# Routed experts: the routing weight of a token comes by DMA broadcast instead of a TensorE selection

## Chip, cores and metric

One core of one Trainium2 chip. The metric is device time in microseconds (us) of one execution, as the median of several runs. The engines are TensorE (PE, its weight loads PEld), VectorE (DVE), ScalarE (ACT), GpSimd (POOL) and SyncE (SP, which here only issues DMAs).

## What is computed

One decoder layer on 128 x 64 tokens of width 128: a sparse attention, then a fixed mixture of experts with gates, then a routed mixture of experts, each followed by a residual and a layer normalization. The change concerns the last of the three and the choice that feeds it:

```python
shared = jax.nn.silu(xf @ Sg) * (xf @ Su) @ Sd
probs = jax.nn.softmax(xf @ Wr, axis=-1)                  # 16 experts
topk_p, topk_i = jax.lax.top_k(probs, K)                  # K = 2
cw = jnp.zeros((T, n_exp)).at[jnp.arange(T)[:, None], topk_i].add(topk_p)
def step(acc, ew):
    wg, wu, wd, c = ew                                    # 64 hidden rows each
    y = jax.nn.silu(xf @ wg) * (xf @ wu) @ wd
    return (acc + y * c[:, None], None)
routed, _ = jax.lax.scan(step, jnp.zeros_like(xf), (Wg, Wu, Wd, cw.T))
```

All experts are computed for all tokens; `cw` is zero where an expert was not chosen.

## The kernel before

The kernel is three stages in sequence, `attention`, `gated_experts` and `routed_experts`, each with its own instruction streams for the engines, written by hand in program order; every engine runs its stream in that order and waits on semaphores. The tokens are cut into 16 chunks of 512 (`NCH`, `CW`).

`gated_experts` (stage 2) also does the routing of a chunk, spread over the places of the next chunk's units: logits (item "F rt"), softmax, top two and the table `cw` on VectorE, and the turn of `cw` into expert rows on TensorE (item "F cT", L872). To keep fp32 accuracy with bf16 matmuls, VectorE splits `cw` into three bf16 parts (`cw3`, L1085 to L1091); the 48 rows of a chunk are copied into `CWT`.

`routed_experts` (stage 3) works a chunk in nine units `j` (`U2`): eight hold two routed experts of 64 hidden rows each, so 128 rows, and the ninth (j = 8) is the shared expert. fp32 products are made of three fp32r matmuls (high x high, low x high, high x low; function `three`). For a unit:

- TensorE: three matmuls into `psgate`, three into `psup` (L1250 to L1252, `project`), then the three down matmuls of the unit three places back (`add`, `LAG2 = 3`), then one bf16 matmul (`spread`, L1264) of a 0/1 table `pick` with `CWT`, which puts the two experts' weights of each token on 64 rows each, in `psweight`.
- ScalarE: silu of `psgate` into `sg` (L1302), then the high part `hh` of the previous unit's result (L1309).
- VectorE: `tu = sg * psup` (L1353), `hg = tu * psweight` (L1356); for j = 8 one product without a weight (L1351). Then the low part `hl = hg - hh` of the previous unit (L1364).
- GpSimd: that low part for units 1, 4 and 7 (`POOL2`, L1228) instead of VectorE.

At the end of a chunk come the residual and the layer normalization of the chunk before: VectorE adds at j = 5 and takes mean and variance at j = 6 (L1369 to L1381), GpSimd makes `rstd` by a power and `shift` (L1232, L1234; in its stream after the work of j = 6), ScalarE scales at j = 8 (`x3s`, L1324), and SyncE, having waited for `x3_made`, stores the chunk with two DMAs (L1204). The lines of GpSimd that set this order:

```python
                    if j == 6 and finish:
                        pool.wait_ge(var_made, 2 * c)
                        pool.tensor_tensor(rstd[:], vare[:], k.minus_half[:, 0:TC, :], ALU.pow).then_inc(rstd_made, 1)
```

In SBUF, `sg` and `tu` have two buffers each and `hg` three; a silu waits until the unit two places back has its `hg` (`gated`).

Of the kernel before, what the change touches and what calls it, by code (L numbers as in the profile page):

```python
# [15 lines left out]
P = 128  # L16
# [673 lines left out]
def gated_experts(nc, k, ctx_w, itok, w_in, w_out, wr):  # L690

    with ExitStack() as ctx:
# [8 lines left out]

        X, XTh, XTl, ident, CWT = k.X, k.XTh, k.XTl, k.ident, k.CWT
# [3 lines left out]
        identb = sb("identb", [P, P], BF16)  # L706

# [19 lines left out]
        mx8 = sb("mx8b", [P, TC, 8])  # L727
        cw, cwr = sb("cw", [P, TC, E2]), sb("cwr", [P, TC, E2])
        cw3 = sb("cw3", [P, TC, 3, E2], BF16)

# [41 lines left out]
        @block.sync  # L772
        def _(sp):
            def load(c, par):
                for src, dst in ((ctx_w, wts), (itok, ids)):
                    for half in range(2):
                        rows = dst[L * half:L * half + L, par].rearrange("k (b s) -> k b s", b=BC)
                        sp.dma_start(rows, src[bass.ds(BC * c, BC)].rearrange("b k s -> k b s")
                                     ).then_inc(gates_loaded[par], 16)

            load(0, 0)
            load(1, 1)
            for n, (w, i) in enumerate(pieces):
# [6 lines left out]
            for pair in range((NCH - 2) // 2):  # L790
                sp.wait_ge(masked, E1 * (2 * pair + 1))
                load(2 * pair + 2, 0)
                sp.wait_ge(masked, E1 * (2 * pair + 2))
                load(2 * pair + 3, 1)

# [43 lines left out]
        def _(pe):  # L839
            pe.wait_ge(consts, 2)  # L840
            pe.wait_ge(spread_consts, 2)
            pe.wait_ge(loaded, 16)
            pe.wait_ge(w_lo, len(pieces))

            def body(c, par, scores, prepare, finish):
# [6 lines left out]
                def item(name):  # L852
# [63 lines left out]
        def _(act):  # L916
            for n, (w, i) in enumerate(pieces):
                act.wait_ge(staged[n % 4], 16 * (n // 4 + 1))
                act.copy((Wih, Woh)[w][:, PIECE * i:PIECE * (i + 1)], stage[:, n % 4]).then_inc(w_hi, 1)
            act.wait_ge(spread_consts, 2)  # L920

            def body(c, par, scores, prepare, finish):
# [20 lines left out]
                for u in range(U1):  # L943
# [27 lines left out]
                    if u == 15 and finish:  # L971
                        bank, done = copied("F cT")
                        act.copy(CWT[0:3 * E2, bass.ds((c - 1) * CW, CW)], bank[0:3 * E2]).then_inc(done, 1)

# [4 lines left out]
        def _(dve):  # L979
            own = Own(dve, own_v)  # L980
            tt, ts, stt = dve.tensor_tensor, dve.tensor_scalar, dve.scalar_tensor_tensor

            dve.memset(CWT[:], 0.0).then_inc(spread_consts, 1)
            dve.wait_ge(consts, 2)
            dve.tensor_copy(identb[:], ident[:]).then_inc(spread_consts, 1)
            for n, (w, i) in enumerate(pieces):
# [3 lines left out]
                   ).then_inc(w_lo, 1)  # L990
            dve.wait_ge(spread_consts, 2)

            def body(c, par, scores, prepare, finish):
# [38 lines left out]
                def step(u, place):  # L1032
# [48 lines left out]
                    elif at == (13, 2):  # L1081
                        own.settle()
                        own.add(stt(cw[:], pr1[:, :, 0:E2], -BIG, pr0[:, :, 0:E2], ALU.is_le, ALU.mult))
                        own.settle()
                        own.add(dve.tensor_copy(cw3[:, :, 0], cw[:]))  # L1085
                    elif at == (14, 0):
                        own.settle()
                        own.add(tt(cw3[:, :, 1], cw[:], cw3[:, :, 0], ALU.subtract))
                        own.add(tt(cwr[:], cw[:], cw3[:, :, 0], ALU.subtract))
                        own.settle()  # L1090
                        tt(cw3[:, :, 2], cwr[:], cw3[:, :, 1], ALU.subtract).then_inc(routed, 1)  # L1091

# [20 lines left out]
RING2 = 6  # L1113
POOL2 = (1, 4, 7)


def routed_experts(nc, k, w_gate, w_up, w_down, out):

    with ExitStack() as ctx:
# [8 lines left out]

        X, XTh, XTl, ident, CWT = k.X, k.XTh, k.XTl, k.ident, k.CWT
# [3 lines left out]
        pick = sb("pick3", [P, U2 - 1, 2, F2], BF16)  # L1133
        sg, tu, hg = sb("sg", [P, 2, CW]), sb("tu", [P, 2, CW]), sb("hg3", [P, 3, CW])

        stage = [t[:, n, 0:PIECE2 * P].rearrange("p (a q) -> p a q", a=PIECE2)
                 for t, m in ((hg, 3), (tu, 2), (sg, 2)) for n in range(m)]
        STAGES = len(stage)
# [52 lines left out]
        def _(sp):  # L1191
# [19 lines left out]
        def _(pool):  # L1211
            for par in range(2):
                pool.memset(x3s[:, par], 0.0).then_inc(stored[par], 32)
            pool.memset(pick[:], 0.0).then_inc(consts, 1)
            pool.wait_ge(consts, 1)
            for part in range(3):

                pool.affine_select(out=pick[:], in_=pick[:], compare_op=ALU.not_equal, fill=1.0, base=-E2 * part,
                                   pattern=[[-2, U2 - 1], [-1, 2], [0, F2]], channel_multiplier=1).then_inc(consts, 1)
                pool.wait_ge(consts, 2 + part)  # L1220
# [19 lines left out]
        def _(pe):  # L1240
            pe.wait_ge(consts, 4)
            pe.wait_ge(w_lo, len(pieces))

            def body(c, par, scores, finish):
# [9 lines left out]
                def project(j):  # L1254
# [76 lines left out]
        def _(dve):  # L1331
# [90 lines left out]
def program(nc, a, out):  # L1422
    with ExitStack() as ctx:
# [33 lines left out]
```

## Time and profile before

| | |
|---|---|
| median of 3 runs | 1464.19 us (1455.93 to 1466.03) |
| profiled execution, its time | 1465.24 us |
| profiled execution, span of its instructions | 1463.4 us |
| TensorE busy | 86% of the span |
| stage 3, first to last matmul | from 1110.7 us on, to 1454.5 us |

The profile is of one execution. Its span runs from the first to the last instruction, 1.8 us less than its time. Durations of matmuls overlap (they are pipelined), so what one costs is read from the distance between starts. "Idle before" a row names what ended the wait of its engine. A chunk is followed best from one `x3s` to the next.

### The profile page before, as it was taken

The page shows a single profiled execution, that of the slowest core. Times are in us where ns is not written, and L with a number is a line of the kernel's source. Part 1 is how long each engine was busy: PE and PEld are TensorE (multiplying, and loading weights), DVE is VectorE, ACT ScalarE, POOL GpSimd, SP SyncE. Part 2 cuts the span into 40 slices and gives each one's busy share as a digit, 9 for nine tenths or more (in the row PEclk, how much of TensorE's full clock was granted, in tenths as well). Part 3 has the DMA queues.
Part 4 walks back from the last instruction along what each step waited for, and adds up shares of the span by engine and source line. Part 5 has one row for each costly group of instructions (what it writes and reads, how often), then busy time and mean ns, then how long its engine had stood idle before and what let it go on. Part 6 is the DMA issues. An engine that isn't in the chain of part 4 may idle for free. (4 is left out here: it accounts for less than half of the span.)

```text
span 1463.4 us, 27314 instructions
## 1 busy us (share of the span) xinstructions
PE 1255.9 (86%) x9815; PEld 911.6 (62%) x9842; DVE 1118.1 (76%) x2739; ACT 842.4 (58%) x1619; POOL 509.0 (35%) x458
## 2 busy tenths in 40 slices
PE   5888888888888837888898888888866999999996
PEld 2555666666666625666666666666644777777774
DVE  1688777877778737887888888888856888878885
ACT  3677777767777425545555545555544555555554
POOL 3011111111111124766667666567542222222222
PEclk9999999999999657999999999999987999999998
DMA  1000000000000011000000000000001000000001
GB/s 31 10 9 9 9 17 9 9 9 9 16 10 2 2 41 60 15 15 15 15 15 15 19 21 20 15 15 15 1 0 49 8 15 15 8 15 15 15 8 22
DMA packets 55222, 22.75 MB, mean 16 GB/s; under 512 B 35888, under 2 KB 54064, under 8 KB 55088
## 3 DMA queue, kind: packets, MB, share of 16 engines
q1 hardware_dynamic: 55088, 21.01, 5.9%
q8 instruction: 79, 1.29, 0.4%
q14 instruction: 55, 0.45, 0.1%
HBM read 16.80 MB, written 4.19 MB: 14 GB/s over the span
## 5 line engine op out<-in xcount | busy, mean ns | idle before, releaser
L820 POOL TENSOR_TENSOR hl<-hg,hh 128x512 fp32r<-128x512 f32 x176 | 248.0, 1416 | 188.3 <-ACT hh L935 151.0
L935 ACT CAST hh<-hg 128x512 fp32r<-128x512 f32 x256 | 158.6, 620 | 221.4 <-DVE hg L1010 221.3
L1010 DVE SCALAR_TENSOR_TENSOR hg<-psH,gs 128x512 f32<-128x512 f32 x256 | 171.0, 684 | 58.9 <-PE psH L883 56.5
L1302 ACT ACTIVATE sg<-psgate 128x512 f32<-128x512 f32 x144 | 85.8, 596 | 146.1 <-PE psup L1252 146.1
L1353 DVE TENSOR_TENSOR tu<-sg,psup 128x512 f32<-128x512 f32 x128 | 87.9, 686 | 63.7 <-ACT sg L1302 63.7
L1029 DVE SCALAR_TENSOR_TENSOR wm<-ids,whl 128x512 fp32r<-128x512 int32 x128 | 136.4, 1067 | 0.0
L1228 POOL TENSOR_TENSOR hl<-hg,hh 128x512 fp32r<-128x512 f32 x48 | 62.0, 1293 | 202.7 <-ACT hh L1309 202.7
L272 POOL TENSOR_TENSOR rstd<-vare,minus_half 128x4 f32<-128x4 f32 x16 | 16.3, 1018 | 334.2 <-DVE vare L645 334.2
L881 PE MATMUL psH<-XTh,Wih 128*128 128x512 f32 x256 | 114.4, 447 | 20.1 <-DVE hg L1010 19.3
L406 PE MATMUL psP<-ident,PR 128*128 128x128 f32 x512 | 93.1, 310 | 42.6 <-ACT PR L504 42.6
L420 PEld LDWEIGHTS psO<-VB,PT 128*64 128x64 f32 x2048 | 77.3, 142 | 58.7 <-ACT PT L498 30.1
L498 ACT COPY PT<-psP 128x512 f32<-128x512 f32 x128 | 74.7, 584 | 64.2 <-PE psP L406 64.2
L899 PE MATMUL psOut<-hh,Woh 128*128 128x512 f32 x256 | 104.5, 408 | 8.1 <-POOL hl L820 8.1
L882 PE MATMUL psH<-XTl,Wih 128*128 128x512 f32 x256 | 105.2, 411 | 0.0
L883 PE MATMUL psH<-XTh,Wil 128*128 128x512 f32 x256 | 104.1, 407 | 0.0
L901 PE MATMUL psOut<-hl,Woh 128*128 128x512 f32 x256 | 103.8, 406 | 0.0
L558 DVE TENSOR_REDUCE nmax<-psS 128x8 f32<-128x512 f32 x128 | 87.3, 682 | 21.3 <-PE psS L395 21.2
L900 PE MATMUL psOut<-hh,Wol 128*128 128x512 f32 x256 | 103.6, 405 | 0.0
L420 PE MATMUL psO<-VB,PT 128*64 128x18 f32 x2048 | 89.5, 217 | 10.9 <-DVE O L571 10.9
L504 ACT ACTIVATE PR<-PR 128x512 f32<-128x512 f32 x128 | 80.8, 631 | 30.2 <-DVE PR L563 30.2
L892 PE MATMUL psG<-wm,ones 128*128 128x512 f32 x128 | 55.3, 432 | 49.1 <-DVE wm L1029 48.8
L406 PEld LDWEIGHTS psP<-ident,PR 128*128 128x128 f32 x512 | 59.5, 152 | 56.3 <-ACT PR L504 51.8
(215 smaller groups left out, 3250.4 us busy)
## 6 DMA issues: line engine op xcount, KB each, us to landing
xin<-in_x SPq DMA_DIRECT2D x32, 128.0 KB, 2.8
wts<-in_ctx SPq DMA_DIRECT2D x32, 128.0 KB, 3.0
ids<-in_itok_BxS2xS SPq DMA_DIRECT2D x32, 128.0 KB, 3.1
out<-x3s SPq DMA_DIRECT2D x32, 128.0 KB, 2.4
hg<-in_w_in SPq DMA_DIRECT2D x4, 256.0 KB, 4.2
hg<-in_w_out SPq DMA_DIRECT2D x4, 256.0 KB, 4.2
hg<-in_w_up SPq DMA_DIRECT2D x2, 192.0 KB, 3.0
hg<-in_w_down SPq DMA_DIRECT2D x2, 192.0 KB, 3.3
```

The lines of the kernel that those rows point to most:

```text
L406: last = pe.transpose(psP[:, q], PR[:, (u - 1) % 2, 2 * q:2 * q + 2, :].rearrange("p a l -> p (a l)"), ident[:])
L420: last = pe.matmul(psO[L * b2:L * b2 + L, 18 * (4 * jp + q):18 * (4 * jp + q + 1)], PT[:, v % 2, q, L * b2:L * b2 + L], VB[:, vp, 2 * t + ...
L820: pool.tensor_tensor(hl[:, u % 4], hg[:, u % 4], hh[:, u % 4].bitcast(F32), ALU.subtract).then_inc(lo_made["gpsimd"], 1)
L881: pe.matmul(bank[:], Wih[:, u], XTh[:, chunk], start=True, stop=False)
L882: pe.matmul(bank[:], Wih[:, u], XTl[:, chunk], start=False, stop=False)
L883: pe.matmul(bank[:], Wil[:, u], XTh[:, chunk], start=False, stop=True).then_inc(hidden, 1)
L899: pe.matmul(o[:], Woh[:, v], hh[:, n], start=(v == 0), stop=False)
L900: pe.matmul(o[:], Wol[:, v], hh[:, n], start=False, stop=False)
L901: pe.matmul(o[:], Woh[:, v], hl[:, n], start=False, stop=(v == U1 - 1)).then_inc(added, 1)
L935: act.copy(hh[:, u % 4], hg[:, u % 4]).then_inc(hi_made, 1)
L1010: stt(hg[:, u % 4], psH[u % 2][:], 0.0, gs[:, u // 2 % 2], ALU.max, ALU.mult).then_inc(gated, 1)
L1029: stt(wm[:, e % MASKS], ids[:, own_par], float(e), whl[:, own_par].bitcast(F32), ALU.is_equal, ALU.mult).then_inc(masked, 1)
```

## The change

The bf16 matmul `spread`, its table `pick`, the three-part split and `CWT` go. Stage 2 now turns `cw` in fp32 (four transposes), copies the 16 rows into `cwT`, and SyncE stores them into a DRAM table `cw_rows`. In stage 3 SyncE loads, for each of the eight routed units, one row per expert onto 64 partitions by a broadcast DMA, two DMAs per unit, into `cwb` with eight buffers. GpSimd multiplies silu(gate) by it into `sc` (two buffers), and VectorE makes `hg = sc * psup` in one product. GpSimd gives up one of its three low parts: `POOL2` is now units 3 and 8. `psup` has three PSUM banks instead of two, the one of `psweight` being free.

```diff
@@ stage 2, SyncE
+            for c in range(NCH + 1):
+                if c + 2 < NCH:
+                    sp.wait_ge(masked, E1 * (c + 1))
+                    load(c + 2, c % 2)
+                if c >= 1:
+                    b, n = GATED.at(c, "F cT")
+                    sp.wait_ge(emptied[b], n)
+                    sp.dma_start(k.cw_rows[:, c - 1], cwT[:]).then_inc(cw_stored, 16)
+            sp.wait_ge(cw_stored, 16 * NCH)
@@ stage 2, TensorE, VectorE
-                            last = pe.matmul(bank[0:3 * E2, P * t:P * t + P],
-                                             cw3[:, t].rearrange("p a e -> p (a e)"), identb[:],
-                                             start=True, stop=True)
+                            last = pe.transpose(bank[0:E2, P * t:P * t + P], cw[:, t], ident[:])
-                        own.add(dve.tensor_copy(cw3[:, :, 0], cw[:]))
...
-POOL2 = (1, 4, 7)
+POOL2 = (3, 8)
+WEIGHTS2 = 8
@@ stage 3, SyncE
             def body(c, par, scores, finish):
+                if scores:
+                    for j in range(U2 - 1):
+                        g = (U2 - 1) * c + j
+                        wait(sp, weighed, g - WEIGHTS2 + 1)
+                        for half in range(2):
+                            sp.dma_start(cwb[F2 * half:F2 * half + F2, g % WEIGHTS2],
+                                         k.cw_rows[2 * j + half, c].partition_broadcast(F2)
+                                         ).then_inc(weights_in[g % WEIGHTS2], 16)
                 if finish:
                     prv = 1 - par
                     sp.wait_ge(x3_made, c)
@@ stage 3, GpSimd
                 for j in range(U2):
+                    if scores and j < U2 - 1:
+                        g = (U2 - 1) * c + j
+                        pool.wait_ge(weights_in[g % WEIGHTS2], 32 * (g // WEIGHTS2 + 1))
+                        pool.wait_ge(silu_made, U2 * c + j + 1)
...
+                        pool.tensor_tensor(sc[:, g % 2], sg[:, (par + j) % 2], cwb[:, g % WEIGHTS2], ALU.mult
+                                           ).then_inc(weighed, 1)
                     if scores and j in POOL2:
@@ stage 3, TensorE
-                    wait(pe, gated, g - 1)
-                    three(psu[b][:], "up", j, XTh[:, chunk], XTl[:, chunk], True, True).then_inc(gate_up, 1)
-
-                def spread(j):
-                    wait(pe, gated, U2 * c + j)
-                    pe.matmul(psc[:], pick[:, j].rearrange("p a f -> p (a f)"), CWT[:, bass.ds(c * CW, CW)],
-                              start=True, stop=True).then_inc(weight, 1)
+                    wait(pe, gated, g - 2)
+                    three(psu[j % 3][:], "up", j, XTh[:, chunk], XTl[:, chunk], True, True).then_inc(gate_up, 1)
@@ stage 3, VectorE
-                        own.add(tt(tu[:, b], sg[:, b], psu[b][:], ALU.mult))
-                        own.settle()
-                        dve.wait_ge(weight, (U2 - 1) * c + j + 1)
-                        tt(hg[:, n], tu[:, b], psc[:], ALU.mult).then_inc(gated, 1)
+                        dve.wait_ge(weighed, (U2 - 1) * c + j + 1)
+                        weighted = sc[:, ((U2 - 1) * c + j) % 2]
+                    tt(hg[:, n], weighted, psu[j % 3][:], ALU.mult).then_inc(gated, 1)
```

The order of SyncE's DMAs in stage 3 before, from the last weight pieces on; `out<-x3s` is the store of a finished chunk, two DMAs each:

```order
L1195 DMA sg<-in_w_down 128x384
L1195 DMA sg<-in_w_gate 128x384
L1195 DMA hg<-in_w_up 128x384
L1195 DMA hg<-in_w_down 128x384
L1204 DMA out<-x3s 64x4x128 x32
```

The same place of SyncE now; `cwb<-cw_rows` are the broadcasts, 16 for a chunk:

```order
L1187 DMA sg<-in_w_gate 128x384
L1187 DMA hg<-in_w_up 128x384
L1187 DMA hg<-in_w_down 128x384
L1196 DMA cwb<-cw_rows 64x512 x32
L1204 DMA out<-x3s 64x4x128 x2
L1196 DMA cwb<-cw_rows 64x512 x16
```

The broadcasts of chunks 0 and 1 are issued ahead of every store; from chunk 2 on, the 16 of a chunk stand behind the store of an earlier chunk, for which SyncE waits first.

GpSimd in stage 3 before, from its constants through chunks 0 and 1 into chunk 2; `hl` is the low part, `rstd` and `shift` belong to the normalization:

```order
L1214 MEMSET pick 128x1024
L1218 AFFINE_SELECT pick<-pick 128x1024 x3
L1228 TENSOR_TENSOR hl<-hg,hh 128x512 x5
L1232 TENSOR_TENSOR rstd<-vare,minus_half 128x4
L1234 TENSOR_TENSOR shift<-nmean,rstd 128x4
L1228 TENSOR_TENSOR hl<-hg,hh 128x512 x3
```

GpSimd now, one chunk in the middle; `sc<-sg,cwb` is the new product:

```order
L1224 TENSOR_TENSOR sc<-sg,cwb 128x512 x4
L1230 TENSOR_TENSOR hl<-hg,hh 128x512
L1224 TENSOR_TENSOR sc<-sg,cwb 128x512 x3
L1234 TENSOR_TENSOR rstd<-vare,minus_half 128x4
L1236 TENSOR_TENSOR shift<-nmean,rstd 128x4
L1224 TENSOR_TENSOR sc<-sg,cwb 128x512
L1230 TENSOR_TENSOR hl<-hg,hh 128x512
```

The product of unit 4 now stands behind the low part of unit 3, that of unit 7 behind `rstd` and `shift`, and that of the next chunk's unit 0 behind the low part of unit 8.

## Rows read from the trace of the kernel before

**Rows 1.** The page: busy time by engine, and the chain that ended last.

```profile
PE 1255.9 (86%) x9815; PEld 911.6 (62%) x9842; DVE 1118.1 (76%) x2739; ACT 842.4 (58%) x1619; POOL 509.0 (35%) x458
...
PE 23%; DVE 1%; ACT 0%; DMA 0%; issue 0%; POOL 0%; SPq 0%; ACTq 0%; DVEq 0%
```

**Rows 2.** Windows: length, busy us (count) of PE, PEld, DVE, ACT, POOL; clock, DMA, GB/s.

```profile
1155.30:1176.40 21.10, 21.10 (x93) 15.78 (x93) 17.00 (x34) 12.01 (x24) 5.09 (x5) 1.00 0.07 14
```

**Rows 3.** Timeline of TensorE over three units: start, duration, line, output and inputs.

```profile
1295.91 0.39 PE L1264 MATMUL psweight<-CWT,pick 128*128 128x512 bf16 x1
...
1298.22 0.39 PE L1264 MATMUL psweight<-CWT,pick 128*128 128x512 bf16 x1
...
1300.53 0.40 PE L1250 MATMUL psgate<-XTh,Wgateh 128*128 128x512 f32 x1
...
1302.63 0.39 PE L1264 MATMUL psweight<-CWT,pick 128*128 128x512 bf16 x1
```

**Rows 4.** Groups of instructions, stage 3 from 1120 to 1440 us: busy, mean; idle before.

```profile
L1309 ACT CAST hh<-hg 128x512 fp32r<-128x512 f32 x137 | 83.9, 613 | 3.3 <-DVE hg L1356 3.3
L1356 DVE TENSOR_TENSOR hg<-tu,psweight 128x512 f32<-128x512 f32 x122 | 83.8, 687 | 4.2
...
L1302 ACT ACTIVATE sg<-psgate 128x512 f32<-128x512 f32 x137 | 81.6, 595 | 136.0 <-PE psup L1252 136.0
...
L1364 DVE TENSOR_TENSOR hl<-hg,hh 128x512 fp32r<-128x512 f32 x91 | 62.3, 685 | 0.0
L1228 POOL TENSOR_TENSOR hl<-hg,hh 128x512 fp32r<-128x512 f32 x46 | 59.5, 1293 | 195.9 <-ACT hh L1309 195.9
```

**Rows 5.** Timeline of a chunk's end, VectorE, GpSimd, ScalarE and SyncE's issue (SPq).

```profile
1297.97 0.87 DVE L1375 BATCH_NORM_STATS2 stats<-y 128x6 f32<-128x128 f32 x4
...
1299.37 0.17 DVE L1381 TENSOR_SCALAR vare<-mv 128x4 f32<-128x4 f32 x1
...
1299.61 1.01 POOL L1232 TENSOR_TENSOR rstd<-vare,minus_half 128x4 f32<-128x4 f32 x1 [3.96 <-DVE vare L1381]
...
1300.69 0.20 POOL L1234 TENSOR_TENSOR shift<-nmean,rstd 128x4 f32<-128x4 f32 x1
...
1300.87 0.62 ACT L1309 CAST hh<-hg 128x512 fp32r<-128x512 f32 x1 [0.24 <-DVE hg L1356]
...
1301.40 1.65 ACT L1324 ACTIVATE x3s<-y,shift,rstd 128x128 f32<-128x128 f32 x4
...
1303.07 1.25 SPq L1204 DMA_DIRECT2D out<-x3s  x2
```

**Rows 6.** Timeline: the first and the fifteenth finished chunk, of sixteen.

```profile
1153.60 1.65 ACT L1324 ACTIVATE x3s<-y,shift,rstd 128x128 f32<-128x128 f32 x4
...
1449.20 1.65 ACT L1324 ACTIVATE x3s<-y,shift,rstd 128x128 f32<-128x128 f32 x4
```

**Rows 7.** DMA issues of stage 3: one on the timeline; by line with KB, us to landing.

```profile
1101.65 0.42 SPq L1195 DMA_DIRECT2D hg<-in_w_up  x1
...
out<-x3s SPq DMA_DIRECT2D x32, 128.0 KB, 2.4
...
hg<-in_w_down SPq DMA_DIRECT2D x2, 192.0 KB, 3.3
```

**Rows 8.** Stage 2: VectorE's low part (ns min/median/max), and GpSimd beside VectorE.

```profile
L1017 DVE TENSOR_TENSOR hl<-hg,hh x80: 676/692/1730, 563.7 to 1070.9; 128x512 fp32r<-128x512 f32 x80
...
568.83 3.00 POOL L820 TENSOR_TENSOR hl<-hg,hh 128x512 fp32r<-128x512 f32 x2 [0.77 <-ACT hh L935]
...
569.31 1.37 DVE L1029 SCALAR_TENSOR_TENSOR wm<-ids,whl 128x512 fp32r<-128x512 int32 x1
```

**Rows 9.** Timeline of the start of stage 3: VectorE's split of a weight piece.

```profile
1104.79 1.50 DVE L1338 TENSOR_TENSOR Wupl<-hg,Wuph 128x384 fp32r<-128x384 f32 x1
```

**Rows 10.** Stage 2: a wait of TensorE, and the window behind it (columns as in rows 2).

```profile
647.12 0.80 PE L892 MATMUL psG<-wm,ones 128*128 128x512 f32 x1 [1.64 <-DVE wm L1029]
...
648.00:650.00 2.00, 2.00 (x8) 1.07 (x8) 1.89 (x4) 1.28 (x3) 0.52 (x1) 0.50 0.00 0
```

More of the change, by code:

```diff
@@ L700, in sem @@
             return ctx.enter_context(nc.semaphore(name))
-        X, XTh, XTl, ident, CWT = k.X, k.XTh, k.XTl, k.ident, k.CWT
+        X, XTh, XTl, ident = k.X, k.XTh, k.XTl, k.ident
         Wih, Wil = sb("Wih", [P, U1, P], F32R), sb("Wil", [P, U1, P], F32R)
@@ L705, in gated_experts @@
         Wr = sb("Wr", [P, E2])
-        identb = sb("identb", [P, P], BF16)
         ones = sb("ones", [P, P], F32R)
@@ L727, in gated_experts @@
         mx8 = sb("mx8b", [P, TC, 8])
-        cw, cwr = sb("cw", [P, TC, E2]), sb("cwr", [P, TC, E2])
-        cw3 = sb("cw3", [P, TC, 3, E2], BF16)
+        cw = sb("cw", [P, TC, E2])
+        cwT = sb("cwT", [E2, CW])
         psH = [ps(f"psH{i}", [P, 512]) for i in range(2)]
@@ L739, in gated_experts @@
         w_lo = sem("weights_low_made")
-        consts, spread_consts = sem("constants_made2"), sem("wide_constants_made")
+        consts, cw_stored = sem("constants_made2"), sem("choices_stored")
         own_v, own_p = sem("vector_results2"), sem("pool_results2")
@@ L788, in _ @@
             sp.dma_start(Wr[:], wr).then_inc(loaded, 16)
[L790 to L794, printed above, removed]
+            for c in range(NCH + 1):
[7 more added lines that the diff above has]
+            sp.wait_ge(cw_stored, 16 * NCH)
         @block.gpsimd
@@ L840, in _ @@
             pe.wait_ge(consts, 2)
-            pe.wait_ge(spread_consts, 2)
             pe.wait_ge(loaded, 16)
@@ L919, in _ @@
                 act.copy((Wih, Woh)[w][:, PIECE * i:PIECE * (i + 1)], stage[:, n % 4]).then_inc(w_hi, 1)
-            act.wait_ge(spread_consts, 2)
             def body(c, par, scores, prepare, finish):
@@ L972, in body @@
                         bank, done = copied("F cT")
-                        act.copy(CWT[0:3 * E2, bass.ds((c - 1) * CW, CW)], bank[0:3 * E2]).then_inc(done, 1)
+                        wait(act, cw_stored, 16 * (c - 1))
+                        act.copy(cwT[:], bank[0:E2]).then_inc(done, 1)
             run_bodies(act, body)
@@ L990, in _ @@
                    ).then_inc(w_lo, 1)
-            dve.wait_ge(spread_consts, 2)
             def body(c, par, scores, prepare, finish):
@@ L1082, in step @@
                         own.settle()
-                        own.add(stt(cw[:], pr1[:, :, 0:E2], -BIG, pr0[:, :, 0:E2], ALU.is_le, ALU.mult))
-                        own.settle()
-                        own.add(dve.tensor_copy(cw3[:, :, 0], cw[:]))
[L1086 to L1091, printed above, removed]
+                        if c >= 2:
+                            b, n = GATED.at(c - 1, "F cT")
+                            dve.wait_ge(emptied[b], n)
+                        stt(cw[:], pr1[:, :, 0:E2], -BIG, pr0[:, :, 0:E2], ALU.is_le, ALU.mult).then_inc(routed, 1)
                 for u in range(U1):
@@ L1127, in sem @@
             return ctx.enter_context(nc.semaphore(name))
-        X, XTh, XTl, ident, CWT = k.X, k.XTh, k.XTl, k.ident, k.CWT
+        X, XTh, XTl, ident = k.X, k.XTh, k.XTl, k.ident
         parts = {}
@@ L1132, in routed_experts @@
             parts[name] = (sb(f"W{name}h", [P, U2, P], F32R), sb(f"W{name}l", [P, U2, P], F32R))
-        pick = sb("pick3", [P, U2 - 1, 2, F2], BF16)
-        sg, tu, hg = sb("sg", [P, 2, CW]), sb("tu", [P, 2, CW]), sb("hg3", [P, 3, CW])
+        cwb = sb("cwb", [P, WEIGHTS2, CW])
+        sc = sb("sc", [P, 2, CW])
+        sg, hg = sb("sg", [P, 2, CW]), sb("hg3", [P, 3, CW])
         stage = [t[:, n, 0:PIECE2 * P].rearrange("p (a q) -> p a q", a=PIECE2)
-                 for t, m in ((hg, 3), (tu, 2), (sg, 2)) for n in range(m)]
+                 for t, m in ((hg, 3), (sc, 2), (sg, 2)) for n in range(m)]
         STAGES = len(stage)
@@ L1146, in routed_experts @@
         psg = [ps(f"psgate{i}", [P, 512]) for i in range(2)]
-        psu = [ps(f"psup{i}", [P, 512]) for i in range(2)]
-        psc = ps("psweight", [P, 512])
+        psu = [ps(f"psup{i}", [P, 512]) for i in range(3)]
         psO = [ps(f"psdown{i}", [P, 512]) for i in range(2)]
@@ L1153, in routed_experts @@
         w_hi, w_lo = sem("experts_high_made"), sem("experts_low_made")
-        consts = sem("constants_made3")
+        weights_in = [sem(f"choice_weights_in{i}") for i in range(WEIGHTS2)]
         own_v = sem("vector_results3")
         gate_up = sem("gate_and_up_filled")
-        weight = sem("weight_spread")
+        weighed = sem("gate_weighed")
         silu_made = sem("silu_made")
@@ L1213, in _ @@
                 pool.memset(x3s[:, par], 0.0).then_inc(stored[par], 32)
[L1214 to L1220, printed above, removed]
             def body(c, par, scores, finish):
                 for j in range(U2):
+                    if scores and j < U2 - 1:
+                        g = (U2 - 1) * c + j
+                        pool.wait_ge(weights_in[g % WEIGHTS2], 32 * (g // WEIGHTS2 + 1))
+                        pool.wait_ge(silu_made, U2 * c + j + 1)
+                        if j >= 2:
+                            wait(pool, gated, U2 * c + j - 1)
+                        else:
+                            wait(pool, gated, U2 * (c - 1) + j + 7)
+                        pool.tensor_tensor(sc[:, g % 2], sg[:, (par + j) % 2], cwb[:, g % WEIGHTS2], ALU.mult
+                                           ).then_inc(weighed, 1)
                     if scores and j in POOL2:
@@ L1240, in _ @@
         def _(pe):
-            pe.wait_ge(consts, 4)
             pe.wait_ge(w_lo, len(pieces))
@@ L1277, in body @@
                         add(j)
-                    if scores and j < U2 - 1:
-                        spread(j)
                     if j == LAG2 + 1 and finish:
@@ L1343, in weigh @@
                 def weigh(j):
-                    g, b, n = U2 * c + j, (par + j) % 2, j % 3
-                    dve.wait_ge(silu_made, g + 1)
+                    g, n = U2 * c + j, j % 3
                     if j >= 3:
@@ L1350, in weigh @@
                     if j == U2 - 1:
-                        tt(hg[:, n], sg[:, b], psu[b][:], ALU.mult).then_inc(gated, 1)
-                    else:
-                        own.add(tt(tu[:, b], sg[:, b], psu[b][:], ALU.mult))
-                        own.settle()
-                        dve.wait_ge(weight, (U2 - 1) * c + j + 1)
-                        tt(hg[:, n], tu[:, b], psc[:], ALU.mult).then_inc(gated, 1)
+                        dve.wait_ge(silu_made, g + 1)
+                        weighted = sg[:, (par + j) % 2]
+                    else:
+                        dve.wait_ge(weighed, (U2 - 1) * c + j + 1)
+                        weighted = sc[:, ((U2 - 1) * c + j) % 2]
+                    tt(hg[:, n], weighted, psu[j % 3][:], ALU.mult).then_inc(gated, 1)
                 def low(j):
@@ L1404, in setup @@
     k.X = ctx.enter_context(nc.sbuf_tensor("X", [P, NCH * TC, D], F32))
+    k.cw_rows = nc.dram_tensor("cw_rows", (E2, NCH, CW), F32, kind="Internal").ap()
     k.XTh = ctx.enter_context(nc.sbuf_tensor("XTh", [P, NCH * CW], F32R))
```

3 lines of the change are left out of this document (removed).

## The prediction

> **What bounds the kernel now.** I read the page's chain first: TensorE is almost all of what it names, and it is busy 86% of the span [rows 1]. The changed units lie in stage 3, so I looked at one chunk there by windows: TensorE is busy for the whole 21.10 us at a granted clock of 1.00, while VectorE has 17.0 us of work, ScalarE 12.0, GpSimd 5.1 [rows 2]. Stage 3 is therefore bound by the issue of matmuls. On the timeline a unit with the weight matmul takes 1298.22 - 1295.91 = 2.31 us, ten matmuls at 0.231; from 1300.53 to the weight matmul at 1302.63 nine take 2.10 [rows 3]. The chunk's length, read from `x3s` to `x3s`, is (1449.20 - 1153.60) / 14 = 21.11 us [rows 6]. The idle times say the same: ScalarE waits for TensorE (136.0 us in 320), GpSimd for ScalarE (195.9) [rows 4].
>
> **What the change takes away.** Eight matmuls of 0.23 us per chunk, 1.8 us of 21.1, or 29 us over 16 chunks. VectorE loses one product of 0.69 per unit [rows 4]. Both are worth something only while TensorE stays the bound.
>
> **What it adds.** GpSimd gets eight products of 128x512 fp32 per chunk and gives up one low part. Its only two-input operation of that shape takes 1.29 us [rows 4], so 10 x 1.29 + 1.2 for `rstd` and `shift` [rows 5] = 14.1 us. That fits a chunk, as does 256 KB of broadcasts per unit. Busy time is not the danger; the order of two queues is.
>
> *SyncE.* The broadcasts of chunk c + 1 stand behind the store of chunk c - 1, which waits for the `x3s` that ScalarE makes at j = 8 of chunk c. Eight buffers cannot run ahead of that. After `x3s` ends (call it 0) SyncE issues two stores (1.25 us) [rows 5], then the first two broadcasts. An issue costs 0.42 to 0.63 (a weight piece, half of the two stores) [rows 5, 7], and a load lands 2.4 to 3.3 us after its issue [rows 7]. The second begins at about 1.75, so the weights of unit 0 are there between 4.1 and 5.1; the DMA engines still hold the store, so I take 4.5. The silu of unit 0, which now follows `x3s` directly, is done by 0.6, and GpSimd's low part of unit 8 by about 2.6 (high part, then 1.29). So unit 0 waits some 1.9 us longer than GpSimd itself would make it wait. The next units' pairs follow at one pair per 0.85 to 1.25 us, faster than products of 1.29.
>
> *GpSimd.* The low part of unit 3 must wait for VectorE and ScalarE to finish unit 3, and the product of unit 4 stands behind it. The product of unit 7 stands behind `rstd`, which waits for VectorE's variance at j = 6; before, only two low parts stood near it.
>
> I followed one chunk with these durations: product 1.29, VectorE's product 0.69 (0.60 between starts), silu 0.60, high part 0.61 (0.50 between starts), low part 0.69 or 1.29 [rows 4], normalization steps as in rows 5. In us after `x3s`:
> - weights 4.5, product 0 at 5.8, `hg` 0 at 6.5. The silu of unit 2 waits for this `hg` and stands behind the high part of unit 0: 7.65.
> - products 2 and 3 until 10.25, `hg` 3 at 10.95. TensorE waited for `hg` 0 and the low part of unit 0 (8.5) and ends unit 4's up at 10.55. Silu 4 and high part 3 end at 11.7, GpSimd's low part 3 at 13.1.
> - products 4 and 5 until 15.7; `hg` 4 at 15.1, high part 4 and silu 6 until 16.25, product 6 until 17.55.
> - on VectorE `hg` 5, low part 4, residual, `hg` 6, low part 5 reach 18.8 at 0.60 each from 15.75; the variance takes 1299.54 - 1297.97 = 1.57: 20.4. `rstd` and `shift` (1.28 from start to end, 0.07 of delay): 21.75.
> - product 7 at 23.05, `hg` 7 at 23.75, its high part and, 0.53 after that begins, `x3s` of 1.65: 25.95.
>
> That is one turn of the loop, since the next broadcasts wait for it: 26.0 us, against 21.1.
>
> The loop also meets a wait that stage 3 does not show yet. VectorE's low part reads two SBUF tiles. In stage 3 it takes 685 ns [rows 4], with GpSimd mostly idle; in stage 2, where GpSimd works more, the same operation reaches 1730 ns, and on the timeline an operation of VectorE that starts at 569.31 takes 1.37 while GpSimd's two low parts take 3.00 instead of 2.6 [rows 8]. VectorE's split at the start of stage 3 shows it as well: 1.50 us for only 128x384, beside GpSimd's building of `pick` [rows 9]. Three places of the loop have a low part of VectorE beside a product of GpSimd: low parts 0 and 1 beside products 2 and 3, low part 4 beside product 6. If each time the later one waits the earlier one out, the walk ends 2.3 us later, at 28.3. If none meets, 26.0. Most of stage 2's are not slowed (median 692), but here the products follow one another; I take 27.5.
>
> The Trainium skill ("SBUF — State Buffer", section "Who interferes with whom") says that a VectorE instruction with two SBUF inputs contends with a GpSimd instruction that reads SBUF, and that the later one blocks until the other is through. Taken at its word this gives the 28.3 end of the walk and 1567 us; the rows show the block, but not how often they will meet here. The rest of the sum stands without it.
>
> **The sum.** Chunks 2 to 15 wait so: 14 turns of 27.5 - 21.11 = 6.4, which is 89.6 us (68 to 101 between 26.0 and 28.3). Chunks 0 and 1 have their weights ahead; chunk 0 runs near 18.7 us (nine units of 2.08), chunk 1 has GpSimd's waits but not the weights', together +1.2. After the last `x3s` the low part of unit 8 comes 0.5 later. At the stage boundary the last store of `cw_rows` must land (0.42 + 2.4 by rows 7) in place of some small VectorE steps: +1.3, an estimate; the first pieces split without `pick`'s building beside them: 1.50 less 0.6, -0.9 [rows 9]. In stage 2 three small steps of VectorE go, some 0.7 us per chunk, but TensorE has an add and the turn to do at that place: between 0 and -11 us over 16 chunks, taken as 0. Total 89.6 + 2.1 = 91.7 on 1465.24, so 1557 by the profiled execution; that is 1 us above the median of 1464.19, so **1556 us**.
>
> **Rivals.**
> - *The expected one.* Products and broadcasts stay hidden and TensorE remains the bound: 1465 - 29, about 1436. It needs every `hg` within the slack of three units, 6.2 us from up to add, less 4.4 for silu, product, `hg`, high and low part: 1.8 us. A wait longer than this decides against it, and the two queues give 3.8 us for the weights (4.5 against silu's 0.6 or so) and 4.2 for product 7 (21.75 against 17.55). For it speaks only the busy time. 0.05.
> - *The weights come in time after all*, because a store and a load pass quicker than rows 7 allow: the loop loses 1.9 us, 25.6: 1465 + 14 x 4.5 + 2 = 1530. 0.13.
> - *TensorE's clock.* Before, stage 3 holds 1.00. Now TensorE idles twice a chunk for some 2 us. In stage 2 a wait of 1.64 us was followed by a matmul of 0.80 instead of 0.39 and a window at 0.50, the 1.2 GHz level [rows 10]. Where that falls on unit 4's up, high part 3 comes 1.2 later, and other places would add as much: 28.7 to 29.9 per chunk, 1573 to 1590. 0.20.
> - *Broadcasts bound the products*: if 64 reads of one 2 KB row made a pair take 3 us, as long as a whole weight piece needs to land, product 3 would start some 4 us late: 1605 to 1625. Against it: 192 KB behind other pieces land in 3.3 us from issue [rows 7], most of which is not repeated for the next. 0.08.
> - No measurable change, by a loop that happens to end at 21: 0.03.
>
> **Chances and range.** Forecast 0.51. About 1% is what a measurement of this kernel tells from no change. Faster by over 1%: 0.05, within 1%: 0.03, slower: 0.92. The range leaves out the first and the last two rivals: 1515 to 1595.
>
> **What would show it.** In the profile of the changed kernel: a chunk of 27 to 28 us from `x3s` to `x3s`, for chunks 2 to 15, and under 20 for chunk 0; GpSimd's first product of a chunk released by a DMA, 4 to 5 us after `x3s`; `rstd` waiting for `vare` with product 7 right behind it; TensorE waiting for `hg` 0 and for low parts 0 and 6; low parts of VectorE over 1 us. It would be wrong if the first product of a chunk starts on its silu, or if a chunk stays under 21 us.

## The result and the profile after

| | before | after |
|---|---|---|
| median of the runs beside each other | 1463.36 us (1455.93 to 1466.03) | 1607.99 us (1606.61 to 1609.46) |
| ratio, 95% interval | | 1.0997 [1.0956, 1.1039] |
| span of the profiled execution | 1463.4 us | 1605.4 us |
| granted TensorE clock, mean | 0.934 | 0.902 |

The change makes the kernel 10% slower. The forecast was 1556 us with a range of 1515 to 1595: the direction and the two queues that do it were as argued, the time is 13 us above the range. What follows is mainly about those missing 52 us.

The page of the changed kernel: busy time by engine, the chain, VectorE's product, GpSimd's new product, then the DMA issues (count, KB each, median us to landing).

```profile
PE 1286.4 (80%) x9714; PEld 935.1 (58%) x9714; DVE 1044.0 (65%) x2561; ACT 846.8 (53%) x1619; POOL 651.8 (41%) x566
...
POOL 8%; PE 7%; DVE 5%; issue 4%; ACT 3%; DMA 2%; SPq 2%; POOLq 0%; DVEq 0%; ACTq 0%
...
L1349 DVE TENSOR_TENSOR hg<-sc,psup 128x512 f32<-128x512 f32 x128 | 87.7, 685 | 268.5 <-POOL sc L1224 268.5
...
L1224 POOL TENSOR_TENSOR sc<-sg,cwb 128x512 f32<-128x512 f32 x128 | 173.3, 1364 | 92.8 <-DMA cwb<-cw_rows 54.8
...
cwb<-cw_rows SPq DMA_DIRECT2D x256, 128.0 KB, 4.0
...
out<-x3s SPq DMA_DIRECT2D x32, 128.0 KB, 2.5
```

In [rows 1] the chain was TensorE's almost alone. Now no engine has more than 8% of it: the work passes from GpSimd to VectorE to TensorE and round again, and each waits for the next. No engine is full; GpSimd, at the head of the chain, is 41% busy.

The first finished chunk and the fifteenth, by ScalarE's `x3s`, answer to [rows 6]:

```profile
1159.69 1.65 ACT L1318 ACTIVATE x3s<-y,shift,rstd 128x128 f32<-128x128 f32 x4
...
1589.33 1.65 ACT L1318 ACTIVATE x3s<-y,shift,rstd 128x128 f32<-128x128 f32 x4
```

A turn of the loop is (1589.33 - 1159.69) / 14 = 30.69 us where it was 21.11. That places the whole loss: 14 x 9.58 = 134.0 in the loop, 1159.69 - 1153.60 = 6.1 ahead of it, (1605.4 - 1589.33) - (1463.4 - 1449.20) = 1.9 behind it; the sum is the 142.0 by which the span grew.

The weights of chunk 1 are loaded ahead. No `x3s` opens this chunk, so its length is read from its silu of unit 0 to that of chunk 2, which follows the first `x3s` directly:

```profile
1135.78 0.60 ACT L1296 ACTIVATE sg<-psgate 128x512 f32<-128x512 f32 x1 [1.22 <-PE psup L1253]
...
1161.25 0.57 ACT L1296 ACTIVATE sg<-psgate 128x512 f32<-128x512 f32 x1
```

Two later chunks by windows (columns as in [rows 2]):

```profile
1161.40:1191.40 30.00, 23.46 (x87) 17.63 (x86) 12.63 (x27) 12.22 (x24) 14.62 (x12) 0.89 0.33 79
1344.60:1374.90 30.30, 24.61 (x87) 18.48 (x86) 13.70 (x27) 12.40 (x25) 14.34 (x12) 0.84 0.44 78
```

The same work takes 1161.25 - 1135.78 = 25.5 us with the weights there and 30 without, and the granted clock, 1.00 from 1135.85 to 1161.34, is 0.89 and 0.84 in the later two. GpSimd on the timeline of that last chunk, which begins at the end of an `x3s` at 1344.61:

```profile
1345.74 1.28 POOL L1230 TENSOR_TENSOR hl<-hg,hh 128x512 fp32r<-128x512 f32 x1 [4.12 <-ACT hh L1303]
1349.86 1.29 POOL L1224 TENSOR_TENSOR sc<-sg,cwb 128x512 f32<-128x512 f32 x1 [2.84 <-DMA cwb<-cw_rows]
1351.43 1.29 POOL L1224 TENSOR_TENSOR sc<-sg,cwb 128x512 f32<-128x512 f32 x1 [0.28 <-DMA cwb<-cw_rows]
1353.22 1.26 POOL L1224 TENSOR_TENSOR sc<-sg,cwb 128x512 f32<-128x512 f32 x1 [0.51 <-ACT sg L1296]
1355.03 1.29 POOL L1224 TENSOR_TENSOR sc<-sg,cwb 128x512 f32<-128x512 f32 x1 [0.54 <-DMA cwb<-cw_rows]
1360.07 1.29 POOL L1230 TENSOR_TENSOR hl<-hg,hh 128x512 fp32r<-128x512 f32 x1 [3.75 <-ACT hh L1303]
1361.31 2.55 POOL L1224 TENSOR_TENSOR sc<-sg,cwb 128x512 f32<-128x512 f32 x2
1364.68 1.73 POOL L1224 TENSOR_TENSOR sc<-sg,cwb 128x512 f32<-128x512 f32 x1 [0.82 <-DVE hg L1349]
1369.36 1.01 POOL L1234 TENSOR_TENSOR rstd<-vare,minus_half 128x4 f32<-128x4 f32 x1 [2.95 <-DVE vare L1374]
1370.44 0.20 POOL L1236 TENSOR_TENSOR shift<-nmean,rstd 128x4 f32<-128x4 f32 x1
1370.60 1.26 POOL L1224 TENSOR_TENSOR sc<-sg,cwb 128x512 f32<-128x512 f32 x1
```

Both queues show as forecast: the first product is released by a DMA, product 4 stands behind low part 3, and product 7 behind `rstd`, which waits 2.95 for the variance. SyncE's issues in the same chunk, the store and then the broadcasts:

```profile
1344.64 1.32 SPq L1204 DMA_DIRECT2D out<-x3s  x2
1346.01 10.21 SPq L1196 DMA_DIRECT2D cwb<-cw_rows  x16
```

Sixteen issues take 10.21 us: 0.64 each, 1.28 per pair, as long as a product of GpSimd. VectorE beside the first products, and TensorE from the down matmuls of unit 0 through gate and up of unit 4:

```profile
1353.42 1.61 DVE L1357 TENSOR_TENSOR hl<-hg,hh 128x512 fp32r<-128x512 f32 x1
...
1355.55 1.31 DVE L1357 TENSOR_TENSOR hl<-hg,hh 128x512 fp32r<-128x512 f32 x1
...
1357.38 0.68 DVE L1357 TENSOR_TENSOR hl<-hg,hh 128x512 fp32r<-128x512 f32 x1
```

```profile
1355.09 0.50 PE L1251 MATMUL psdown<-hh,Wdownh 128*128 128x512 f32 x1 [2.12 <-DVE hl L1357]
...
1356.02 0.63 PE L1251 MATMUL psgate<-XTh,Wgateh 128*128 128x512 f32 x1
1356.45 0.63 PE L1252 MATMUL psgate<-XTh,Wgatel 128*128 128x512 f32 x1
...
1357.73 0.63 PE L1252 MATMUL psup<-XTh,Wupl 128*128 128x512 f32 x1
1358.15 0.63 PE L1253 MATMUL psup<-XTl,Wuph 128*128 128x512 f32 x1
```

Low parts 0 and 1 take 1.61 and 1.31 beside products 2 and 3, low part 2 only 0.68 with GpSimd idle. TensorE had waited 2.12, and the matmuls of unit 4 start 0.43 apart instead of the 0.231 of [rows 3]: the 1.2 GHz level.

### The profile page after: what moved, and what is told of

It is laid out like the page before. It is cut to its first block and busy times, and to the rows that moved or that the text cites. A ratio compares the mean times of both kernels' runs of the same rounds, so it can differ in the third digit from the quotient of the medians.

```text
span 1605.4 us, 27311 instructions
## 1 busy us (share of the span) xinstructions
PE 1286.4 (80%) x9714; PEld 935.1 (58%) x9714; DVE 1044.0 (65%) x2561; ACT 846.8 (53%) x1619; POOL 651.8 (41%) x566
## 3 DMA queue, kind: packets, MB, share of 16 engines
q8 instruction: 78, 1.28, 0.3%
## 5 line engine op out<-in xcount | busy, mean ns | idle before, releaser
L823 POOL TENSOR_TENSOR hl<-hg,hh 128x512 fp32r<-128x512 f32 x176 | 250.7, 1430 | 193.2 <-ACT hh L933 150.2
L933 ACT CAST hh<-hg 128x512 fp32r<-128x512 f32 x256 | 158.6, 620 | 229.3 <-DVE hg L1006 228.9
L1349 DVE TENSOR_TENSOR hg<-sc,psup 128x512 f32<-128x512 f32 x128 | 87.7, 685 | 268.5 <-POOL sc L1224 268.5
L1224 POOL TENSOR_TENSOR sc<-sg,cwb 128x512 f32<-128x512 f32 x128 | 173.3, 1364 | 92.8 <-DMA cwb<-cw_rows 54.8
L1303 ACT CAST hh<-hg 128x512 fp32r<-128x512 f32 x144 | 88.9, 617 | 216.1 <-DVE hg L1349 213.1
L1025 DVE SCALAR_TENSOR_TENSOR wm<-ids,whl 128x512 fp32r<-128x512 int32 x128 | 141.1, 1103 | 0.0
L1251 PE MATMUL psdown<-hh,Wdownh 128*128 128x512 f32 x144 | 70.7, 491 | 73.1 <-DVE hl L1357 72.4
```

Source lines behind the costliest of these rows:

```text
L823: pool.tensor_tensor(hl[:, u % 4], hg[:, u % 4], hh[:, u % 4].bitcast(F32), ALU.subtract).then_inc(lo_made["gpsimd"], 1)
L933: act.copy(hh[:, u % 4], hg[:, u % 4]).then_inc(hi_made, 1)
L1025: stt(wm[:, e % MASKS], ids[:, own_par], float(e), whl[:, own_par].bitcast(F32), ALU.is_equal, ALU.mult).then_inc(masked, 1)
L1224: pool.tensor_tensor(sc[:, g % 2], sg[:, (par + j) % 2], cwb[:, g % WEIGHTS2], ALU.mult).then_inc(weighed, 1)
L1251: pe.matmul(bank, wh[:, j], hi, start=start, stop=False)
L1349: tt(hg[:, n], weighted, psu[j % 3][:], ALU.mult).then_inc(gated, 1)
```

## The experiments

The theories: the forecast's (weights' order on SyncE, `rstd`'s order on GpSimd, SBUF reads of GpSimd and VectorE in each other's way), the clock as a cost of its own, and, as rival, GpSimd's product in the chain itself, whatever the order. "Chunk" is the mean turn by the starts of the stores.

| run | what | us | ratio to before | chunk us |
|---|---|---|---|---|
| after | the change | 1607.99 | 1.0997 [1.0956, 1.1039] | 30.69 |
| e1 | broadcasts ahead of the store | 1528.33 | 1.0458 [1.0269, 1.0648] | 25.57 |
| e2 | `rstd` after product 7 | 1579.55 | 1.0809 [1.0699, 1.0918] | 28.72 |
| e3 | both | 1504.73 | 1.0297 [1.0187, 1.0406] | 23.44 |
| e4 | TensorE kept busy in its waits | 1589.18 | 1.0875 [1.0764, 1.0985] | 29.24 |
| e6 | e3, no low part on GpSimd | 1486.41 | 1.0169 [1.0147, 1.0192] | 22.23 |
| e5 | VectorE makes both products | 1457.02 | 0.9974 [0.9952, 0.9996] | 20.45 |
| e8 | e5, one low part on GpSimd | 1455.19 | 0.9981 [0.9961, 1.0] | 20.27 |
| e7 | e5, no low part on GpSimd | 1448.68 | 0.9923 [0.9894, 0.9953] | 19.91 |

**e1, the weights' order.** SyncE issues the broadcasts of chunk c + 1 before it waits for `x3s` of chunk c - 1; each still waits for its buffer.

```diff
             def body(c, par, scores, finish):
-                if scores:
-                    for j in range(U2 - 1):
...
+                if c + 1 < NCH:
+                    weights(c + 1)
                 if finish:
                     prv = 1 - par
                     sp.wait_ge(x3_made, c)
```

> SyncE issues the broadcasts of chunk c + 1 ahead of the store that belongs to body c; nothing else changes. Queue-order theory (the loop from x3s over store, broadcasts, products and normalization back to x3s sets the chunk): product 0 of a chunk starts after GpSimd's low part of unit 8, about 2.4 us after x3s instead of 5.2, and products 1 and 3 no longer wait for a DMA, so a chunk falls from 30.7 to about 27 us and the time to about 1555. Rival, GpSimd itself (products of 1.3 to 1.8 us and the shared port set the chunk wherever the weights are): under 1 us per chunk, above 1590. Rival, clock: the two low-clock stretches stay and eat the gain, 1580 to 1600.

Measured: 80 us off the changed kernel (the two runs, 1538 and 1519 us, lie 70 and 89 below it), 5.1 a chunk. That is more than the 3.7 expected and more than GpSimd's waits for `cwb` (54.8 us in 14 turns, 3.9 each). A chunk of 25.57 is also what chunk 1 took in the changed kernel (25.5), where the weights were there. GpSimd on its timeline, up to product 3:

```profile
1317.74 1.29 POOL L1235 TENSOR_TENSOR hl<-hg,hh 128x512 fp32r<-128x512 f32 x1 [4.13 <-ACT hh L1308]
1318.99 2.53 POOL L1229 TENSOR_TENSOR sc<-sg,cwb 128x512 f32<-128x512 f32 x2
1322.35 2.97 POOL L1229 TENSOR_TENSOR sc<-sg,cwb 128x512 f32<-128x512 f32 x2 [0.83 <-DVE hg L1354]
```

No product waits for a DMA here any more; unit 0's starts right behind the low part of unit 8. Two neighbouring chunks by windows:

```profile
1316.70:1342.20 25.50, 20.63 (x85) 15.23 (x84) 12.65 (x27) 12.33 (x24) 14.69 (x12) 0.98 0.30 93
1342.20:1367.60 25.40, 21.64 (x85) 16.39 (x84) 12.65 (x27) 12.41 (x24) 14.71 (x12) 0.90 0.36 94
```

The clock is 0.98 and 0.90 where it was 0.84 to 0.89, so part of the gain may be the clock's; no run separates the two. Of the single edits this one takes away most.

**e2, the order on GpSimd.** `rstd` and `shift` come after the product of unit 7 instead of before it.

```diff
-                    if j == 6 and finish:
+                    if j == 7 and finish:
```

> GpSimd makes rstd and shift after product 7 instead of before it; the broadcasts stay behind the store. Queue-order theory: product 7 starts on silu 7, some 2.1 us earlier, x3s follows the variance by 3.4 instead of 5.3 us, a chunk falls by about 1.9 to 28.8 us, the time to about 1580. If rstd then waits longer than product 7 saves: no change, 1600 to 1610.

Measured 1579.55, 28 us off, 2.0 a chunk, as expected. GpSimd's products 6 and 7 now run back to back, and `rstd` comes after them:

```profile
1322.61 2.99 POOL L1224 TENSOR_TENSOR sc<-sg,cwb 128x512 f32<-128x512 f32 x2 [0.82 <-DVE hg L1349]
1327.70 1.01 POOL L1234 TENSOR_TENSOR rstd<-vare,minus_half 128x4 f32<-128x4 f32 x1 [2.10 <-DVE vare L1374]
```

**e3, both.**

> Both edits of order: broadcasts ahead of the store, rstd behind product 7. Queue-order theory: the gains add, 30.7 - 3.5 - 1.9 = 25.3 us per chunk, about 1530, still slower than before because low part 3 holds product 4 up on GpSimd and VectorE's low parts meet the products. GpSimd theory: above 1580. If one wait only stood in for the other: as the better of the two alone, about 1555.

Measured 1504.73: 103 us off against 80 + 28 = 108 for the two alone, and 7.25 a chunk against 5.1 + 2.0, so they add within e1's spread, and e1's larger gain is the reason that the expected 1530 was too high. The clock holds 1.00 here, and a chunk is still 2.3 us longer than before:

```profile
1304.24:1327.68 23.44, 20.73 (x87) 15.12 (x86) 13.06 (x27) 12.36 (x24) 14.78 (x12) 1.00 0.35 101
```

TensorE has 20.73 us of work in 23.44; with both orders mended it is still not the bound.

**e4, the clock by itself.** The changed kernel with 20 more matmuls per chunk at the places where TensorE waits, into the bank of the chunk's transposes while it is free; these sums are never read.

```diff
+                def fill(n):
+                    pe.wait_ge(y_made, c - 1) if c > 1 else None
+                    for _ in range(n):
+                        pe.matmul(psT[:], parts["gate"][0][:, 0], XTh[:, bass.ds(c * CW, CW)], start=True, stop=True)
...
+                    if j == 3 and c >= 1:
+                        fill(7)
```

> The changed kernel with 20 extra matmuls of 128x512 per chunk, whose result nobody reads, in the three places where TensorE waits longest (9 ahead of down 6, 7 ahead of up 3, 4 ahead of down 0). Clock theory (part of the 3.2 us per chunk above the forecast is matmuls at 1.2 GHz on the path to high part 3): granted clock in stage 3 rises from about 0.87 to near 1.00, units 3 and 4 finish 1.5 to 1.9 us earlier, a chunk of 28.8 to 29.3 us, the time 1580 to 1590. Queue and port alone: no gain, or up to 10 us lost to the extra matmuls, 1605 to 1620.

Measured 1589.18: more matmuls, and 19 us less. The two ratios' intervals just overlap, so I go by the traces, where a chunk is 29.24 against 30.69. One chunk by windows, and TensorE from the down matmuls of unit 0 to the last up matmul of unit 4:

```profile
1336.53:1365.05 28.52, 25.19 (x107) 18.97 (x106) 12.63 (x27) 12.23 (x24) 14.75 (x12) 1.00 0.42 83
```

```profile
1345.91 0.50 PE L1251 MATMUL psdown<-hh,Wdownh 128*128 128x512 f32 x1
...
1346.71 0.39 PE L1251 MATMUL psgate<-XTh,Wgateh 128*128 128x512 f32 x1
...
1347.87 0.40 PE L1253 MATMUL psup<-XTl,Wuph 128*128 128x512 f32 x1
```

The clock is 1.00 and these nine take 1347.87 - 1345.91 = 1.96 from first to last start, against 3.06 in the changed kernel. The clock's share is then 1.45 us a chunk or more, if the added matmuls, which make nothing that another engine waits for, save nothing by themselves.

**e5, GpSimd out of the chain.** The broadcasts of e1, but VectorE makes `sc = sg * psup` and then `hg = sc * cwb`; GpSimd has the low parts 1, 4 and 7 as before.

```diff
-POOL2 = (3, 8)
+POOL2 = (1, 4, 7)
...
-                    tt(hg[:, n], weighted, psu[j % 3][:], ALU.mult).then_inc(gated, 1)
...
+                        own.add(tt(sc[:, j % 2], sg[:, (par + j) % 2], psu[j % 3][:], ALU.mult))
+                        own.settle()
+                        dve.wait_ge(weights_in[w % WEIGHTS2], 32 * (w // WEIGHTS2 + 1))
+                        tt(hg[:, n], sc[:, j % 2], cwb[:, w % WEIGHTS2], ALU.mult).then_inc(gated, 1)
```

> The broadcasts stay (issued ahead of the store), but GpSimd makes no product: VectorE makes silu(gate) * up and then times cwb, as it did with psweight, and GpSimd has low parts 1, 4 and 7 again. Queue-order theory: with no product on GpSimd nothing stands behind low part or rstd, TensorE is the bound again at 9 x 2.08 + 0.35 = 19.1 to 19.6 us per chunk, and the kernel is faster than before by about 8 x 0.23 us x 16 less 2 us at the stage boundary: 1437 to 1448. Rival, the broadcasts themselves (DMA or the wait for them) cost: 21 us per chunk or more, 1465 or slower. Rival, VectorE (17.0 us of work per chunk) with its second product now reading two SBUF tiles beside GpSimd: about 20.5 us, 1455.

Measured 1457.02 and 20.45 a chunk, as the rival said: VectorE's product, now with two SBUF inputs, takes 907 ns on average, where the product with `psweight` in PSUM took 687 [rows 4]. Six of the eight in a chunk take 0.69 us and two 1.41 and 1.67. VectorE's two products in the steady chunks:

```profile
L1346 DVE TENSOR_TENSOR hg<-sc,cwb 128x512 f32<-128x512 f32 x102 | 92.6, 907 | 3.5
L1343 DVE TENSOR_TENSOR sc<-sg,psup 128x512 f32<-128x512 f32 x102 | 69.3, 679 | 20.9 <-ACT sg L1291 19.1
```

**e6, GpSimd's low parts away, its products left.** e3 with `POOL2 = ()`.

> Both edits of order, and GpSimd makes no low part (VectorE makes all nine), so no product stands behind one; rstd stays behind product 7. Queue-order theory: the wait of product 4 behind low part 3 (about 2 us) and of product 0 behind low part 8 go, a chunk falls from 23.4 to about 21, the time to about 1470. GpSimd's speed and the shared port alone: VectorE's two more low parts beside products cost as much as they give, 23 to 24 us per chunk, 1500 to 1515.

Measured 1486.41, between the two times expected (1470, and 1500 to 1515). The low part no longer stands before product 4, but VectorE makes nine low parts beside GpSimd's eight products. In a steady chunk four of them are lengthened (0.96 to 1.61 us), and two products (1.73 and 1.75). The mean of the low parts:

```profile
L1362 DVE TENSOR_TENSOR hl<-hg,hh 128x512 fp32r<-128x512 f32 x112 | 107.5, 960 | 0.0
```

That is 960 ns against 685 [rows 4]; nine times a chunk it makes 2.5 us of VectorE. What part of the remaining 1.1 us a chunk over before is that and what the length of the product itself, no run separates.

**e7 and e8, the blocked reads by themselves.** e5 with `POOL2 = ()`, and with `POOL2 = (4,)`.

> As the version with both products on VectorE (e5), but VectorE makes all nine low parts itself and GpSimd makes none. If the product that reads sc and cwb, 904 ns on average in e5 against 687 for the same product before, is slow because GpSimd reads SBUF beside it, it falls to 680 to 690 ns, and VectorE's work in a chunk is 18.43 - 8 x 0.22 + 3 x 0.68 = 18.7 us, still under TensorE's 19.8: chunk 20.0 to 20.5 us, 1448 to 1457 us. If the product is slow by its own operands, it stays at 0.90, VectorE's work is 20.5 us and the chunk 21.5 us or more: 1470 us or more.

> As e5 with one low part (unit 4) on GpSimd instead of three. By the theory that GpSimd's reads lengthen VectorE's product, the mean of that product lies between e5's 904 ns and 690, only the one or two products beside unit 4's low part being long, VectorE's work is 18.4 to 18.7 us a chunk and the time that of the version without any, within 3 us: 1448 to 1457 us. By the rival that the product is slow by itself: mean 900 ns, 1465 us or more.

Measured 1448.68 and 1455.19 on the same chip. In e7 the product of two SBUF tiles takes 692 ns in all 128 cases (e7, then e8: min/median/max):

```profile
L1346 DVE TENSOR_TENSOR hg<-sc,cwb x128: 691/692/696, 1119.4 to 1432.5; 128x512 f32<-128x512 f32 x128
```

```profile
L1346 DVE TENSOR_TENSOR hg<-sc,cwb x128: 691/693/1673, 1119.5 to 1438.1; 128x512 f32<-128x512 f32 x128
```

In e8 the one that meets unit 4's low part is long; GpSimd and VectorE there:

```profile
1310.03 1.29 POOL L1225 TENSOR_TENSOR hl<-hg,hh 128x512 fp32r<-128x512 f32 x1 [13.06 <-ACT hh L1298]
```

```profile
1310.21 1.66 DVE L1346 TENSOR_TENSOR hg<-sc,cwb 128x512 f32<-128x512 f32 x1
```

So the length comes from GpSimd's low part beside the product, not from the product's operands alone. That e8 would come within 3 us of e7 was wrong: one met low part costs 0.36 us a chunk and 6.5 us in all. e7 beats both kernels:

```profile
1296.11:1316.03 19.92, 19.57 (x87) 15.44 (x86) 18.51 (x37) 12.37 (x24) 1.22 (x2) 1.00 0.43 122
```

TensorE is the bound again, 19.57 of 19.92 us, with the selection matmul gone and GpSimd left with `rstd` alone. The chunk is 1.2 us shorter than before, of the 1.8 that the removed matmuls were worth.

## Why the forecast was wrong, step by step

**Held.** TensorE stopped being the bound; the first product of a chunk is released by a DMA and product 7 by `rstd`; mending the two orders brings 103 us together. The expected rival (1436) fails: no run with the product on GpSimd (e1, e2, e3, e6) comes back to the time before. But the two queues were not all that stood against it, since with both mended (e3) a chunk is still 2.3 us longer than before. The blocked reads held in kind and in size. All three places meet: low parts 0 and 1 take 1.61 and 1.31, product 6 takes 1.73. On the path of the chunk shown they cost 1.61 - 0.68 = 0.93 and 1.73 - 1.29 = 0.44, together 1.4, where the step from the walk's 26.0 to 27.5 had allowed 1.5.

**Failed: the turn of the loop, 27.5 us, "14 turns of 27.5 - 21.11 = 6.4, which is 89.6 us".** It was 30.69 and 134.0, which makes 44 of the missing 52 us. The steps that failed are the clock, put at nothing in the sum, and the weights, priced too low. In the chunk of the rows above, in us after `x3s`, forecast by the walk (26.0, without blocked reads) and measured:

| step | walk | measured | late by |
|---|---|---|---|
| weights of unit 0 | 4.5 | 5.24 | 0.7 |
| low part 0 done (1353.42 + 1.61) | 8.5 | 10.4 | 1.9 |
| high part 3 done | 11.7 | 15.3 | 3.6 |
| low part 3 done | 13.1 | 16.7 | 3.6 |
| product 6 done | 17.55 | 21.8 | 4.25 |
| product 7 done | 23.05 | 27.2 | 4.15 |
| `x3s` done | 25.95 | 30.24 | 4.3 |

Beside the blocked reads, which 27.5 had covered, the lateness has two pieces.
- *Weights.* "I take 4.5", between 4.1 and 5.1. It was 5.24 here, and 5.2 to 6.9 over the 14 chunks, 5.8 on average. Issue was priced at up to 0.63 and was 0.64 after all; landing was priced at 2.4 to 3.3 from a weight piece and the stores [rows 7], and is 4.0 at the median. Pairs follow at 1.28 us, not 0.85 to 1.25, so later products wait too. GpSimd was to lose some 1.9 us a chunk to this; it waits 3.9, and e1 takes 5.1 off.
- *The clock.* Priced as a rival, 1.2 us where it falls on unit 4's up, with 0.20. It fell exactly there: between low part 0 (1.9 late) and high part 3 (3.6) lie 1.7 us, of which 3.06 - 1.96 = 1.1 is the distance between starts and 0.2 the last matmul's length, by e4. This belonged in the sum: [rows 10] had shown it behind a wait of 1.64, and the rival itself counted two waits of some 2 us a chunk.

With 0.7 + 0.9 + 1.3 + 0.4 and some 0.3 between `hg` 0 and low part 0, the walk's 26.0 comes to 29.6 of the 30.24; the rest lies in small steps. The mean of 30.69 is higher because this chunk is one of the shorter ones: of the four above 31 us, three wait 4.4 to 4.8 us for `cwb`, this one 3.7, and the shortest (29.66) 2.9. So 27.5 left out the clock altogether and priced the DMA too low. The rival of the clock is not exclusive with the forecast: the clock falls with the waits that the forecast named (it holds 1.00 where e3 shortens them and where e4 fills them in part), and should have been added, not set beside it.

By the runs, of the 9.6 us that a chunk lost, 5.1 go with the weights' order and 2.0 with that of `rstd`; with both the clock is back at 1.00. Some 2.3 remain (e3), and 1.2 of them go when GpSimd makes no low part (e6).

**Failed in part: the ends of the loop.** "Together +1.2" for chunks 0 and 1 and +1.3 - 0.9 at the boundary: 1.6, measured 6.1. The first matmul of stage 3 starts 1112.57 - 1110.67 = 1.9 later; the other 4.2 lie in chunks 0 and 1. By the silu of unit 0, chunk 0 takes 20.2 (before: 19.7) where 18.7 was forecast, though no product in it waits for a broadcast; the forecast had it run at TensorE's pace, without GpSimd's product. Chunk 1 takes 25.5 where the forecast comes to 2 x 21.11 + 1.2 - 18.7 = 24.7. Behind the loop 0.5 was forecast and 1.9 measured; no run shows why.

**The broadcasts' rival** named 1605 to 1625, and the time fell there by another way. It had product 3 wait some 4 us; the row shows 0.54, which was off the path, since TensorE came later still.

The Trainium skill ("SBUF — State Buffer", section "Who interferes with whom") says that a VectorE instruction with two SBUF inputs contends with a GpSimd instruction that reads SBUF, and that what they contend for is an exclusive lock. The trace agrees for the low part: in e8 GpSimd's low part ends at 1311.32 and VectorE's product 0.55 later, 0.97 longer than alone; in the changed kernel the same row type of VectorE with one input in PSUM (L1349) takes 685 on average and at most 690. But not every instruction of GpSimd holds VectorE up: in e8 a product that starts at 1316.49, inside `rstd` (128x4, 1315.95 to 1316.96), takes its 0.69.

## What to carry to other kernels

Work moved to an idle engine is priced by where it stands in the chain and whom it blocks, not by that engine's free time: GpSimd is 41% busy in a kernel that the move made 10% slower. A load that stands in one queue behind a store is as late as the store; issue it before the wait. When a forecast contains new waits of TensorE, and a row shows a lower clock behind such a wait, what that clock costs belongs in the sum and not beside it as a rival.

## What the hardware showed beyond expectation

- A broadcast of one 2 KB row onto 64 partitions costs SyncE 0.64 us to issue and lands 4.0 us later at the median (2.7 to 6.5); in e1, where 16 of them take 19.87 us to issue instead of 10.21, it lands 3.0 later (2.7 to 4.9). A 192 KB weight piece took 0.42 and 3.3 [rows 7].
- The blocking goes both ways: GpSimd's product, 1.29 alone, reached 1.82 us, VectorE's low part 1.79, where 0.69 is its time alone.
- Twenty matmuls a chunk that compute nothing made the kernel some 19 us faster, with the clock at 1.00 instead of 0.84 to 0.90.
